# A two-image transformer kernel: output weights centred on chip for three normalisations, and another front for the second layer

## The chip, the cores and the metric

The kernel runs on all 8 cores of one Trainium2 chip. The batch of 16 images is split, two images to a core, and the cores run the same program without talking to each other. The metric is the device time in microseconds (us) of the slowest core. TensorE is called PE here, VectorE DVE, ScalarE ACT, GpSimd POOL, and SP is the engine that issues most of the DMAs.

## The reference

Each image gives 16 image tokens (patches of 16 x 16 with four shifted copies, normalised and projected to 192) and is joined with 128 text tokens: 144 tokens of width 192. Four residual steps follow, each with its own layer normalisation in front:

```
h = concat(tok(x), txt)
h = h + causal_attention(LN(h)) @ Wp0 + bp0                     # layer 0, 12 heads
h = h + (attention with a top-2 LoRA gate)(LN(h)) @ Wp1 + bp1   # layer 1, 8 LoRA experts
h = h + differential_attention(LN(h)) @ W_out                   # layer 2
h = h + (shared + top-2 of 8 SwiGLU experts)(LN(h))             # layer 3
LN(h) = (h - mean(h)) / sqrt(var(h) + 1e-5)                     # no weights in it
```

In layer 1 the gate's softmax over 8 experts picks two; their probabilities weigh the rank-16 LoRA parts that are added to q, k and v. A tie in a top-2 goes to the lower index. In layer 2, as the batch axis of the inner attention is the head axis here, the kernel computes per-token attention between heads. Matrix products are in fp32, or in fp32 split in two fp32r halves (layer 3).

## The kernel before, in words

A core holds its 2 x 144 = 288 tokens as columns. The residual stream `h` is kept transposed, `[96 rows, 2 halves of the width, 288 columns]`, so every product has the model width on the partitions. Nothing is scheduled by a planner: each engine's program is written out by hand in order, and semaphores join them. What stands in an engine's program behind a wait stays behind it.

The stages, in time order: patch tokens (0 to 24 us), layer 0 attention (to 52.7), its output projection and the residual (L1287, L799), the second normalisation, the layer 1 front (gate, LoRA, projections, keys), layer 1 attention (to 93.9), projection and residual, the third normalisation, layer 2 ("mix", L1298 to L1322), the fourth normalisation, and 27 blocks of the expert layer (L1392 to L1411), then the output.

A normalisation in layers 1 and 2 is written as follows (helpers `layernorm` at L1080 on PE and L690 on DVE, `square` at L436 on ACT):

1. DVE adds projection, bias and `h` (L799, `residual`), two instructions per image.
2. PE multiplies `h` with a matrix of 1/192 (L1084), which leaves the mean on every row; DVE subtracts it (L696) and has `xc`.
3. ACT squares `xc` (L439), one half of the width at a time; PE sums the squares of each token by six narrow products (L1091).
4. DVE takes the inverse root by a bit trick and nine tiny steps (L592 to L600); PE spreads it over the rows (L1076), DVE multiplies (L704) and has `y`.

Between these steps PE runs fillers, bf16 products of no use (`keep_clock`, L986): 5 after the mean, 9 (in layer 2: 6) before the spread, 4 after it. The fourth normalisation (L1359 to L1371) does the same on the stream in another split, 128 + 64 rows, copied first from PSUM into `h3` (L533, L912). There the sum `h + o @ W_out` is built in PSUM banks 6 and 7: products of `h` with a 0/1 matrix `to_ab` (L1095, L1099) stand in the third normalisation, the products with `w_mix` (L1322) in the mix stage.

The layer 1 front on PE (L1214 to L1239): gate logits (L1220), LoRA down (L1224), three of four projections (L1110), the transpose of the choice `disp_x` (L1231), the last projection, one filler, the LoRA up products (L1116), values (L1128), first scores (L1144). DVE meanwhile makes the choice (`top2`, L706 to L729, and L811), multiplies it with the LoRA part (L815), masks the keys (`kbd`, L825) and scales half of the queries (L829). ACT copies the choice out of PSUM (L483), and the keys (L486).

SP issues all weight loads in a fixed order, POOL splits the expert weights of the first five experts into halves and waits once, at L380, for `adrep_ready`.

Of the kernel before, what the change touches and what calls it, by code (L numbers as in the profile page):

```python
# [28 lines left out]
T = TI + TT  # L29
# [42 lines left out]
MEAN_BANKS = [7, 2]  # L72
VALUE_BANKS = [4, 6]
SPREAD_BANK = [6, 6, 3]
# [7 lines left out]
def program(nc, a, out):  # L82
    ctx = ExitStack()
    with ctx:
# [14 lines left out]
        w_out = [sb(f"w_out{l}", [R, C, D]) for l in range(2)]  # L99
        w_mix = sb("w_mix", [R, C, DA + 2 * DB])  # L100
        to_ab = sb("to_ab", [R, C, DA + 2 * DB])
        b_out = sb("b_out", [R, 2, C])
# [52 lines left out]
        o = sb("o", [R, C, N])  # L155
        disp_x = sb("disp_x", [TR, NT, NE, RANK])
        disp_s = sb("disp_s", [128, N])
# [4 lines left out]
        cmp1, cmp2 = (sb(n, [TR, NT, NE, NE]) for n in ("cmp1", "cmp2"))  # L162
# [9 lines left out]
        def part(n_rows, first, pattern=None, **sizes):  # L172
# [31 lines left out]
        h3 = part(128, 8640, c=2, n=N)  # L204
# [29 lines left out]
        proj_done, h3_copied = sem("proj_done"), sem("h3_copied")  # L234
        logits_done, gate_sub, gate_exp = sem("logits_done"), sem("gate_sub"), sem("gate_exp")
        down_lora, disp_ready, disp_done, disp_sb, ad_ready, adrep_ready = (
            sem(n) for n in ("down_lora", "disp_ready", "disp_done", "disp_sb", "ad_ready", "adrep_ready"))
# [12 lines left out]
        b_done, b_half, out_ready, stored = sem("b_done"), sem("b_half"), sem("out_ready"), sem("stored")  # L250

        layer = [[(w_out[0], "w_out0"), (b_out, "b_out")],
# [6 lines left out]
        loads = [16 * (len(layer[l]) + len(biases[l])) for l in range(3)]  # L259
# [58 lines left out]
        def _(sp):  # L318
# [16 lines left out]
            for l in range(3):  # L335
                if l:
                    raw_in(l - 1)
                for t, n in layer[l]:
                    if t.shape[0] == R + 1:
                        sp.dma_start(t[0:R], a[n][0:R]).then_inc(ld_l[l], 16)  # L340
                    else:
                        sp.dma_start(full(t), a[n]).then_inc(ld_l[l], 16)
                for t, n in biases[l]:
                    sp.dma_start(t[R:R + 1, 0], a[n][R:R + 1, 0]).then_inc(ld_l[l], 16)
            for e in range(2, E1):
                sp.wait_ge(w_split, e - 1)
                raw_in(e)
            sp.wait_ge(out_ready, 1)
            sp.dma_start(out[0:DA], o_ab[:, 0]).then_inc(stored, 16)
            sp.wait_ge(out_ready, 2)  # L350
            sp.dma_start(out[DA:D], o_ab[0:DB, 1]).then_inc(stored, 16)
# [4 lines left out]
        def _(pool):  # L356
# [4 lines left out]
            mem(full(y), 1.0)  # L361
            mem(rbc[:, :, :, 128:T], 1.0)
# [47 lines left out]
        def _(act):  # L410
# [61 lines left out]
            for l in range(2):  # L472
                if l == 1:
                    square(l)
# [3 lines left out]
                    for dst, src in ((wa_hi[:, e], raw_a[:, e % 2]), (wb[:, e], raw_b[:, e % 2]),  # L478
# [3 lines left out]
                    act.wait_ge(disp_done, 1)  # L482
                    copy(full(disp_s), ps[:, 7, 32:32 + N]).then_inc(disp_sb, 1)  # L483
                    act.wait_ge(k_done, 3)
                    for b in range(G):
                        copy(k[:, :, image(b)], ps[0:R, 2:4, image(b)]).then_inc(k_ready, 1)  # L486
                    act.wait_ge(q_done, 3)
                    nc.scalar.mul(q[:, 0], ps[0:R, 0, 0:N], QSCALE[l]).then_inc(q_ready, 1)
                exp_a(l, 0, 0)
# [29 lines left out]
            def mix_output(i):  # L519
                for c in range(C):  # L520
                    act.wait_ge(av_sum, C * i + c + 1)
                    copy(o[:, c, i * TR:(i + 1) * TR], ps[0:R, 2 * i + c, 0:TR]).then_inc(mix_out, 1)
# [10 lines left out]
            copy(h3[:, 0], ps[:, 6, 0:N]).then_inc(h3_copied, 1)  # L533
            for c in range(2):
                act.wait_ge(xc_done, 2 * 3 + c + 1)
                fn(sq[:, c], xc3[:, c], ACT.Square).then_inc(sq_done, 1)
# [29 lines left out]
            for j in range(NJ):  # L566
# [3 lines left out]
                for e, first in SPLIT_AT.items():  # L570
                    if 0 <= j - first < JE:
                        weights(e, j - first)
                        if j - first == JE - 1:
                            weights(e, JE)

# [961 lines left out]
```

## Time and profile before

| | us |
|---|---|
| median of 2 runs | 207.54 (206.14 and 208.95) |
| the profiled execution, time | 204.79 |
| its span on the slowest core (core 3) | 203.0 |
| spans of the 8 cores | 199.6 to 203.0 |
| busy, core 3 | PE 190.2, DVE 142.8, ACT 73.7, POOL 44.6 |

The time of the profiled execution is its span plus 1.8 us around it. A busy PE is partly fillers: L986 makes 28.9 us of the 190.2. The chain of waits, followed back from the last instruction, gives PE 68% of the span, DVE 17%, DMA 7%, ACT 3%. Where the chain lists a line on PE, PE went from one instruction to the next with nothing to wait for; fillers in that list are a sign that the useful work behind them may have been waiting for another engine, or that it could have begun earlier. A row of the chain gives the start, the time it took on the chain, and the line with the number of instructions (one fp32 product is two records on PE).

### The profile page before, as it was taken

What the parts mean: (1) busy time and instruction counts of PE and PEld (TensorE: products, weight loads), DVE (VectorE), ACT (ScalarE), POOL (GpSimd) and SP (SyncE); (2) the same over time, 40 slices, a digit from 0 to 9 for tenths busy, and PEclk for the clock granted to TensorE, in tenths of its full rate; (3) what the DMA queues carried; (4) which work ended last, traced back from release to release, by engine and by line L of the source; (5) the groups of instructions that cost most, each with busy time, mean ns of one, the idle gap of its engine ahead of it and who ended that gap; (6) DMA issues with size and microseconds to landing.
All of it is one profiled execution on the core that took longest, in us unless ns stands there. A gap on an engine that the chain in (4) does not pass through costs nothing.

```text
span 203.0 us, 3780 instructions; the slowest of 8 cores (199.6 to 203.0 us)
## 1 busy us (share of the span) xinstructions
PE 190.2 (94%) x1414; PEld 150.2 (74%) x1414; DVE 142.8 (70%) x369; ACT 73.7 (36%) x242; POOL 44.6 (22%) x95
## 2 busy tenths in 40 slices
PE   7985999999999999989999999989999999999992
PEld 2452566766856665667668899856899999999991
DVE  0865368797546578793569999826868996998573
ACT  2110235872014245950122011021626745673330
POOL 4000009999900499910000000000000000000000
PEclk9998799999999999999999999999999999999999
DMA  6999997061400065160000000000000235000001
GB/s 148 263 307 251 263 287 182 10 213 43 175 0 0 0 213 171 46 210 8 0 0 3 0 0 3 0 0 3 0 2 5 80 139 210 0 0 0 3 0 44
DMA packets 7591, 16.64 MB, mean 82 GB/s; under 512 B 1524, under 2 KB 2740, under 8 KB 7574
## 3 DMA queue, kind: packets, MB, share of 16 engines
q1 hardware_dynamic: 7158, 16.22, 27.2%
q10 hardware_dynamic: 416, 0.20, 0.4%
q8 instruction: 11, 0.18, 0.3%
q14 instruction: 6, 0.05, 0.1%
HBM read 16.19 MB, written 0.22 MB: 81 GB/s over the span
## 4 chain that ended last, share of the span: by engine, by line
PE 68%; DVE 17%; DMA 7%; ACT 3%; SPq 2%; issue 2%; DVEq 0%
DMA work<-in_wtok 7%; PE ps L986 6%; PE ps L1392 3%; PE ps L1396 3%; PE ps L1395 3%; PE ps L1394 3%; PE ps L1313 3%; PE ps L1393 3%; PE ps L1144 3%; PE ps L1298 3%; PE ps L1128 2%; PE ps L1207 2%; PE ps L1040 2%; PE ps L1287 2%; DVE work L312 2%; PE ps L1305 2%
## 5 line engine op out<-in xcount | busy, mean ns | idle before, releaser
L986 PE MATMUL ps<-filler 128*128 128x512 bf16 x100 | 28.9, 412 | 2.0 <-POOL ones_d L360 1.3
L451 ACT ACTIVATE work<-ps,nmax 128x128 f32<-128x128 f32 (+1 forms) x48 | 18.4, 527 | 9.0 <-DVE nmax L746 9.0
L546 ACT ACTIVATE work<-ps 128x288 f32<-128x288 f32 x27 | 11.0, 412 | 24.4 <-PE ps L1396 24.4
L986 PEld LDWEIGHTS ps<-filler 128*128 128x128 bf16 x100 | 10.0, 106 | 12.8 <-issue 4.3
L1392 PE MATMUL ps<-y_hi,wa_hi 128*128 128x288 f32 x54 | 16.6, 307 | 0.4 <-DVE work L929 0.4
L927 DVE TENSOR_TENSOR work<-work,ps 128x288 f32<-128x288 f32 x24 | 10.9, 453 | 8.1 <-ACT work L546 7.2
L1396 PE MATMUL ps<-y_lo,wb 128*128 128x288 f32 x54 | 15.9, 295 | 0.0
L1395 PE MATMUL ps<-y_hi,wb 128*128 128x288 f32 x54 | 15.9, 294 | 0.0
L1393 PE MATMUL ps<-y_lo,wa_hi 128*128 128x288 f32 x54 | 15.9, 294 | 0.0
L1394 PE MATMUL ps<-y_hi,wa_lo 128*128 128x288 f32 x54 | 15.9, 294 | 0.0
L383 POOL TENSOR_TENSOR wb<-raw_b,wb 64x192 fp32r<-64x192 f32 x20 | 11.3, 599 | 13.3 <-DVE adrep L818 13.0
L929 DVE TENSOR_TENSOR work<-work,ps 128x288 f32<-128x288 f32 x27 | 12.2, 453 | 1.1 <-DVE work L927 0.2
L933 DVE TENSOR_TENSOR hid_lo<-work,hid_hi 128x288 fp32r<-128x288 f32 x27 | 12.2, 452 | 0.1
L552 ACT CAST hid_hi<-work 128x288 fp32r<-128x288 f32 x27 | 11.5, 425 | 1.1 <-DVE work L929 1.1
L451 ACT ACTIVATION_READ_ACCUMULATOR work<-ps,nmax 128x1 f32 x48 | 11.8, 246 | 0.0
L1313 PE MATMUL ps<-const,work 96*96 96x96 f32 x120 | 11.2, 249 | 0.3 <-DVE work L312 0.3
L372 POOL TENSOR_TENSOR wa_lo<-raw_a,wa_hi 128x192 fp32r<-128x192 f32 x20 | 11.3, 597 | 0.5 <-POOL wb L383 0.2
L1313 PEld LDWEIGHTS ps<-const,work 96*96 96x96 f32 x120 | 10.7, 165 | 0.6 <-DVE work L312 0.5
L1392 PEld LDWEIGHTS ps<-y_hi,wa_hi 128*128 128x128 f32 x54 | 10.1, 187 | 0.6 <-DVE work L929 0.6
L394 POOL CAST wa_hi<-raw_a 128x384 fp32r<-128x384 f32 x8 | 4.2, 523 | 27.8 <-DVE work L669 27.3
L1393 PEld LDWEIGHTS ps<-y_lo,wa_hi 128*128 128x128 f32 x54 | 10.2, 188 | 0.0
L1394 PEld LDWEIGHTS ps<-y_hi,wa_lo 128*128 128x128 f32 x54 | 10.2, 188 | 0.0
(268 smaller groups left out, 454.7 us busy)
## 6 DMA issues: line engine op xcount, KB each, us to landing
raw_a<-in_wgu_a SPq DMA_DIRECT2D x9, 384.0 KB, 3.3
raw_b<-in_wgu_b SPq DMA_DIRECT2D x9, 384.0 KB, 4.1
work<-in_wtok SPq DMA_DIRECT2D x5, 576.0 KB, 10.2
raw_d<-in_wdn SPq DMA_DIRECT2D x9, 288.0 KB, 4.4
w_qkv<-in_w_qkv SPq DMA_DIRECT2D x3, 432.0 KB, 13.2
work<-in_tok_x SPq DMA_DIRECT2D x1, 480.0 KB, 3.7
w_out<-in_w_out SPq DMA_DIRECT2D x2, 144.0 KB, 12.0
lora_b<-in_lora_b SPq DMA_DIRECT2D x1, 288.0 KB
```

The costliest lines, as they stand in the source:

```text
L372: tt(wa_lo[:, s, n, f], raw_a[:, r, n, f], wa_hi[:, s, n, f].bitcast(F32), ALU.subtract)
L451: ins = fn(pa[:, b, hh // HC, 0:KEYS[l], hh % HC], src, ACT.Exp, bias=nmax[:, b, hh:hh + 1], accum_out=total[:, b, hh:hh + 1])
L552: copy(hid_hi[:, j % 4], u_hid[:, j % 4]).then_inc(hidhi_ready, 1)
L929: tt(u_hid[:, i], (t_hid if e else s_hid)[:, i], ps[:, up_bank, 0:N], ALU.mult).then_inc(up_used, 1)
L933: tt(hid_lo[:, j % 4], u_hid[:, j % 4], hid_hi[:, j % 4].bitcast(F32), ALU.subtract)\
L986: mm(ps[:, bk, :], full(filler), filler[:, :].unsqueeze(1).to_broadcast([128, 4, 128]), start=True, stop=True)
L1313: ins = mm(ps[0:R, 2 * i + c, 0:TR], prod[i][:, b * D + c * R:b * D + (c + 1) * R], ident[0:TR, 0:TR], start=b == 0, stop=b == terms - 1)
L1392: mm(dst, wa_hi[:, s, n, cols], y_hi[:, 0], start=True, stop=False)
L1393: mm(dst, wa_hi[:, s, n, cols], y_lo[:, 0], start=False, stop=False)
L1394: mm(dst, wa_lo[:, s, n, cols], y_hi[:, 0], start=False, stop=False)
L1395: mm(dst, wb[:, s, n, cols], y_hi[:, 1], start=False, stop=False)
L1396: mm(dst, wb[:, s, n, cols], y_lo[:, 1], start=False, stop=True).then_inc(done, 1)
```

## The change

- Centring by the weights: since a mean over the width is linear, ACT subtracts from each row of the output weights its own mean (`centre`, new; into `w_c`). The product with `w_c` is then already centred, and DVE adds it to the centred `xc` of the layer before in one instruction per image. The mean products, the two subtractions and the bias operand go; the output bias becomes row 97 of `w_out`, loaded by four single-row DMAs of 96 separate elements. The `b_out` load goes.
- The uncentred stream is still needed: after layer 0 by four products with `w_out` (`uncentred`) and one DVE add into `h`; after layer 1 directly in PSUM banks 6 and 7 (products with `to_ab`, a copy `to_b` and `w_out[1]`) in the third normalisation.
- In the mix stage the centred stream is built in banks 0 and 1: three products of `to_ab` with `xc` stand before the first `mix_project`, and `w_c` takes the place of `w_mix`. The uncentred products with `w_mix` (four) stand in the fourth normalisation. `h3` and its copies go; ACT squares from PSUM.
- Fillers: 5+9+4 become 0+9+4 (layer 1), 5+6 become 1+4+3 (layer 2), 5+9+4 become 1+6+4 (layer 3).
- The expert layer adds to banks 6 and 7 that hold the residual already; the output is copied from there, the 64-row part first, the 128-row part by ACT.
- Layer 1 front: logits in three banks, each half of the width as soon as its `y` is there; `top2` with a subtraction and a threshold (`before` times -2^-30) for comparison, equality, product and sum; the last step writes the wide `disp_x` at once; ACT copies the LoRA part instead of the choice; keys are masked straight from PSUM, and ACT copies them for the tail afterwards.

```diff
-            def layernorm(l, src, centred, normed, n_rows):
-                tokens = [image(b) for b in range(G)] if l < 3 else [slice(0, N)]
-                for n, part_of in enumerate(tokens):
-                    dve.wait_ge(mean_done, G * l + n + 1)
...
-                        ins = tt(centred[:, c, part_of], src[:, c, part_of], mean, ALU.subtract)
...
+            def layernorm(l, centred, normed, n_rows):
                 dve.wait_ge(var_done, l)
...
             def square(l):
+                for b in range(G):
+                    act.wait_ge(xc_done, 2 * l + b + 1)
+                    fn(sq[0:R, :, image(b)], xc[:, :, image(b)], ACT.Square).then_inc(sq_done, 1)
+
+            def centre(l, w, width):
+                act.wait_ge(ld_l[l], loads[l])
                 for c in range(C):
-                    act.wait_ge(xc_done, 2 * l + c + 1)
-                    fn(sq[0:R, c], xc[:, c], ACT.Square).then_inc(sq_done, 1)
+                    n_rows = rows(c) if l < 2 else R
+                    fn(w_c[0:n_rows, c, 0:D], w[0:n_rows, c, 0:D], ACT.Identity, scale=-1.0 / D,
+                       accum_out=w_mean[0:n_rows, c:c + 1]).then_inc(w_summed, 1)
+                act.wait_ge(w_summed, C * (l + 1))
+                for c in range(C):
+                    n_rows = rows(c) if l < 2 else R
+                    fn(w_c[0:n_rows, c, 0:width], w[0:n_rows, c, 0:width], ACT.Identity,
+                       bias=w_mean[0:n_rows, c:c + 1]).then_inc(w_centred, 1)
...
                 spread(l, 0)
+                centre(l, w_out[l], D)
                 spread(l, 1)
             square(2)
+            centre(2, w_mix, DA + 2 * DB)
...
             def residual(l):
-                dve.wait_ge(ld_l[0], loads[0])
                 for b in range(G):
                     dve.wait_ge(proj_done, G * l + b + 1)
-                    for c in range(C):
-                        ins = stt(h[:, c, image(b)], ps[0:R, bank(b, c), 0:T], b_out[:, l, c:c + 1], h[:, c, image(b)],
-                                  ALU.add, ALU.add)
-                    ins.then_inc(h_ready, 1)
+                    tt(xc[:, :, image(b)], ps[0:R, bank(b, 0):bank(b, C), 0:T], xc[:, :, image(b)], ALU.add)\
+                        .then_inc(xc_done, 1)
...
             def layernorm(l):
-                for b in range(G):
-                    pe.wait_ge(h_ready, G * l + b)
+                if l == 1:
+                    uncentred(0)
+                else:
+                    pe.wait_ge(ld_l[2], loads[2])
+                    pe.wait_ge(h_ready, 2)
+                    mm(ps[:, 7, 0:N], full(to_b), h[:, 1, :], start=True, stop=False)
                     for c in range(C):
-                        ins = mm(ps[0:R, MEAN_BANKS[b], 0:T], ones_d[0:R, 0:R], h[:, c, image(b)], start=c == 0,
-                                 stop=c == C - 1)
-                    ins.then_inc(mean_done, 1)
-                keep_clock(5, 3)
...
+                        mm(ps[0:DB, 7, 0:N], w_out[1][0:rows(c), c, DA:D], o[0:rows(c), c, :], start=False, stop=False)
+                    keep_clock(1, 2)
...
                 if l == 2:
-                    mm(ps[:, 7, 0:N], to_ab[:, 1, DA:], h[:, 1, :], start=True, stop=False)
-                    keep_clock(6, 0)
-                    spread_rs(l, ps[:, SPREAD_BANK[l], R:R + N], R)
                     for c in range(C):
                         mm(ps[:, 6, 0:N], to_ab[:, c, 0:DA], h[:, c, :], start=c == 0, stop=False)
+                    for c in range(C):
+                        mm(ps[:, 6, 0:N], w_out[1][0:rows(c), c, 0:DA], o[0:rows(c), c, :], start=False, stop=False)
+                    keep_clock(4, 2)
+                    spread_rs(l, ps[:, SPREAD_BANK[l], R:R + N], R)
+                    keep_clock(3, 0)
                     return
...
+            pe.wait_ge(mix_out, C)
+            for bk, first, last in ((0, 0, DA), (1, DA, DA + 2 * DB)):
+                for c in range(C):
+                    if bk == 0 or c == 1:
+                        mm(ps[:, bk, 0:N], to_ab[:, c, first:last], xc[:, c, :], start=c == bk, stop=False)
+            pe.wait_ge(w_centred, C * 3)
             mix_project(0, 0)
...
-            pe.wait_ge(h3_copied, 1)
-            mm(ps[:, 0, 0:N], full(ones_d), h3[:, 0], start=True, stop=False)
-            pe.wait_ge(h_ready, 2 + 2 * G)
-            mm(ps[:, 0, 0:N], ones_d[0:DB], h3[0:DB, 1], start=False, stop=True).then_inc(mean_done, 1)
-            keep_clock(5, 3)
+            for c in range(C):
+                mm(ps[0:DB, 7, 0:N], w_mix[:, c, DA:DA + DB], o[0:R, c, :], start=False, stop=False)
+            keep_clock(1, 2)
...
             ins.then_inc(var_done, 1)
-            keep_clock(9, 3)
+            for c in range(C):
+                mm(ps[:, 6, 0:N], w_mix[:, c, 0:DA], o[0:R, c, :], start=False, stop=False)
+            keep_clock(6, 2)
             spread_rs(3, ps[:, 2, 0:N], 128)
...
-                tt(full(cmp1), other, own, ALU.is_gt)
-                step(tt(full(cmp2), other, own, ALU.is_equal))
-                step(tt(full(cmp2), full(cmp2), full(before), ALU.mult))
+                dve.wait_ge(tie_ready, 1)
+                step(tt(full(cmp1), other, own, ALU.subtract))
+                step(stt(full(cmp1), full(cmp1), DIFF_SCALE, full(before), ALU.mult, ALU.is_gt))
                 first_blocks(0)
-                step(tt(full(cmp1), full(cmp1), full(cmp2), ALU.add))
...
                 if l == 1:
+                    dve.wait_ge(k_done, 3)
                     for b in range(G):
-                        dve.wait_ge(k_ready, 2 + b)
                         for m in range(2):
-                            ins = ts(kbd[:, :, m, image(b)], k[:, :, image(b)], parity[:, m:m + 1], None, ALU.mult)
+                            ins = ts(kbd[:, :, m, image(b)], ps[0:R, 2:4, image(b)], parity[:, m:m + 1], None, ALU.mult)
...
+                for c in range(C if l < 2 else 0):
+                    sp.dma_start(w_out[l][R:R + 1, 0, c * R:(c + 1) * R], a["b_out"][:, l, c].unsqueeze(0),
+                                 allow_slow_non_contiguous=True)\
+                        .then_inc(ld_l[l], 16)
```

## Rows read from the trace of the kernel before

**Rows 1.** The page: busy us, share of the span, instructions.
```profile
PE 190.2 (94%) x1414; PEld 150.2 (74%) x1414; DVE 142.8 (70%) x369; ACT 73.7 (36%) x242; POOL 44.6 (22%) x95
```
**Rows 2.** Windows: stretch, length, busy us of each engine, clock, DMA share, GB/s.
```profile
61.50:71.40 9.90, 9.66 (x50) 6.75 (x50) 5.90 (x21) 3.84 (x9) 2.70 (x5) 1.00 0.00 0
```
**Rows 3.** Chain of waits, second normalisation: start us, us, engine, line, count.
```profile
52.70 2.04 PE ps L1287 x16
...
57.27 0.96 PE ps L1091 x12
58.24 1.97 PE ps L986 x9
...
60.48 0.86 PE ps L986 x4
61.48 1.16 PE ps L1220 x12
```
**Rows 4.** Chain of waits, layer 1 front.
```profile
63.71 2.92 PE ps L1110 x12
...
68.16 1.07 PE ps L1116 x4
...
69.68 1.31 DVE work L825 x2
...
71.41 0.39 PE ps L986
```
**Rows 5.** DVE timeline, layer 1 front: start, us, line, operation, forms.
```profile
65.10 0.35 DVE L726 TENSOR_TENSOR cmp<-cmp 96x192 f32<-96x192 f32 x1
...
70.91 0.44 DVE L829 TENSOR_SCALAR q<-ps 96x288 f32<-96x288 f32 x1
```
**Rows 6.** Chain of waits, third normalisation.
```profile
93.93 1.97 PE ps L1287 x16
...
99.98 1.30 PE ps L986 x6
...
101.63 1.00 PE ps L1099 x4
102.63 5.82 PE ps L1298 x24
```
**Rows 7.** Chain of waits, end of the mix and fourth normalisation.
```profile
123.04 2.28 PE ps L1313 x24
...
132.72 0.47 PE ps L1322 x2
...
136.28 1.10 PE ps L1366 x12
137.38 2.05 PE ps L986 x9
...
140.59 1.66 PE ps L1375 x12
```
**Rows 8.** Chain of waits, start of the experts and the end.
```profile
144.92 0.47 DVE work L929
145.43 0.40 PE ps L1392
...
199.19 0.45 DVE work L971
```
**Rows 9.** ACT timeline: last spread of layer 1, first two silus.
```profile
90.85 0.37 ACT L469 COPY rbc<-ps 96x256 f32<-96x256 f32 x1 [0.67 <-PE ps L1192]
...
144.31 0.71 ACT L546 ACTIVATE work<-ps 128x288 f32<-128x288 f32 x2
```
**Rows 10.** Windows, early: the clock and the loads.
```profile
20.00:22.00 2.00, 2.00 (x12) 0.81 (x9) 0.42 (x2) 0.39 (x2) 0.00 (x0) 0.50 1.07 312
...
36.00:38.00 2.00, 2.00 (x16) 1.19 (x15) 1.74 (x3) 1.42 (x9) 1.92 (x5) 1.00 0.01 4
```
**Rows 11.** The page, DMA queue: packets, MB, share of 16 engines' time.
```profile
q1 hardware_dynamic: 7158, 16.22, 27.2%
```

More of the change, by code:

```diff
@@ L258, in program @@
         biases = [[], [(w_gate, "w_gate"), (w_qkv[1], "w_qkv1")], []]
-        loads = [16 * (len(layer[l]) + len(biases[l])) for l in range(3)]
+        loads = [16 * (len(layer[l]) + len(biases[l]) + (1 if l == 2 else C)) for l in range(3)]
         def bank(b, n):
@@ L361, in _ @@
             mem(full(y), 1.0)
+            mem(full(o), 1.0)
+            mem(full(to_b), 0.0)
             mem(rbc[:, :, :, 128:T], 1.0)
@@ L473, in _ @@
                 if l == 1:
+                    act.wait_ge(ld_l[1], loads[1])
+                    nc.scalar.mul(full(before), full(before), -TIE).then_inc(tie_ready, 1)
                     square(l)
@@ L532, in _ @@
             act.wait_ge(proj_done, 2 * G + 1)
[L533 to L536, printed above, removed]
+            fn(sq[:, 0], ps[:, 0, 0:N], ACT.Square).then_inc(sq_done, 1)
+            act.wait_ge(xc_done, 2 * 3 + 1)
+            fn(sq[:, 1], xc3[:, 1], ACT.Square).then_inc(sq_done, 1)
             for c in range(2):
@@ L574, in _ @@
                             weights(e, JE)
+            act.wait_ge(down_done, NJ)
+            copy(o_ab[:, 0], ps[:, 6, 0:N]).then_inc(out_ready, 1)
         @block.vector
@@ L1286, in _ @@
                         for i in range(C):
-                            ins = mm(ps[0:R, bank(b, c), 0:T], w_out[l][:, i, c * R:(c + 1) * R], o[:, i, image(b)],
-                                     start=i == 0, stop=i == C - 1)
+                            ins = mm(ps[0:R, bank(b, c), 0:T], w_c[0:rows(i), i, c * R:(c + 1) * R],
+                                     o[0:rows(i), i, image(b)], start=i == 0, stop=i == C - 1)
                     ins.then_inc(proj_done, 1)
-            pe.wait_ge(ld_l[2], loads[2])
             layernorm(2)
@@ L1320, in mix_project @@
                 pe.wait_ge(mix_out, C * i + c + 1)
-                for bk, first, last in ((6, 0, DA), (7, DA, DA + 2 * DB)):
-                    ins = mm(ps[:, bk, cols], w_mix[:, c, first:last], o[:, c, cols], start=False,
+                for bk, first, last in ((0, 0, DA), (1, DA, DA + 2 * DB)):
+                    ins = mm(ps[:, bk, cols], w_c[0:R, c, first:last], o[0:R, c, cols], start=False,
                              stop=i == NT - 1 and c == C - 1)
@@ L1343, in _ @@
             sum_values(1, 0)
+            pe.wait_ge(mix_out, C)
+            for bk, first, last in ((0, 0, DA), (1, DA, DA + 2 * DB)):
+                for c in range(C):
+                    if bk == 0 or c == 1:
+                        mm(ps[:, bk, 0:N], to_ab[:, c, first:last], xc[:, c, :], start=c == bk, stop=False)
+            pe.wait_ge(w_centred, C * 3)
             mix_project(0, 0)
```

151 lines of the change are left out of this document (83 added, 68 removed).

## The prediction

> **What bounds the kernel now.** I read the busy shares first: PE is busy for 94% of the span [rows 1]. That does not say that its work binds, since fillers count as busy. So I read the chain of waits, in order of time, over the stretches that the change touches, then the timelines of DVE and ACT there. What is to be seen:
>
> In the second normalisation the projection ends at 54.74 (52.70 + 2.04) and the gate logits begin at 61.48 [rows 3]. The chain runs through PE nearly everywhere: even where DVE takes the inverse root, the chain goes through nine fillers (58.24 to 60.21), which end after DVE. The third is the same from 95.90 (93.93 + 1.97) to 102.63 [rows 6], the fourth from 133.19 (132.72 + 0.47) to 140.59 [rows 7]. So in each I count the **instruction stream of PE** before and after, and ask whether DVE and ACT keep ahead of it. In the layer 1 front PE is busy 9.66 of 9.90 us [rows 2], mostly with real products; up to 69.23 it waits for nobody, then for the keys.
>
> Prices: an fp32 product 288 columns wide takes 2.92 / 6 = 0.487 us [rows 4], a filler 1.30 / 6 = 0.217 [rows 6], a 288-wide DVE instruction out of PSUM 0.44, a 192-wide DVE step 0.35 [rows 5], an ACT copy of 256 columns 0.37 [rows 9].
>
> **Second normalisation.** Gone are the mean products, their five fillers and the subtractions; new on PE are four 288-wide products (1.95). Then as before the variance (0.96), nine fillers (1.97), spread (60.48 - 60.21 = 0.27), four fillers (0.86) [rows 3]. From 54.74 that ends at 60.75. The logits of the first half no longer wait for the second half of `y`, so they start there: 0.73 earlier. Cover: DVE adds the last image by 55.2, ACT has squared it by 55.7, both before PE ends the four products at 56.69. DVE then adds 576 columns into `h`: not in the trace, between 0.75 (twice the columns of 0.44 without a second start) and 0.9, so to 57.6 at latest; the variance ends at 57.65. I take nothing for it; were it 0.3 longer it would cost 0.3.
>
> **Layer 1 front.** The choice loses two 192-wide steps and a spread, about 0.8 on DVE, but the first of the instructions it feeds on PE stands behind three projections that PE is still busy with. On the path: 0. The same holds for the copy of the LoRA part in place of the choice, for the three banks and for ACT's new order. Keys: today the first up products end at 69.23 (68.16 + 1.07), ACT copies until 69.68, two masks take 1.31, then the queries 0.44, and the scores' filler starts at 71.41 [rows 4, 5]. After: two masks from PSUM at 0.44 end at 70.1 in today's time, the queries wait for the second up products (68.16 + 1.95 = 70.11) and end at 70.6. PE is then the later one: after 70.11 it has three value products 192 wide (0.325 each), to 71.08. Gain 0.33, bounds 0.2 and 0.4; the full DVE gain of 0.8 is cut off by PE. ACT's copy of 576 columns comes later, and is needed only by the second scores, a value group later.
>
> The rows on these masks: 0.655 each from SBUF (1.31 / 2), 0.44 for the same width from PSUM [rows 4, 5], with POOL working in this stretch (2.70 us) [rows 2]. A rule speaks against the move: by the Trainium skill, VectorE: DVE Perf Modes, "Mode 2×_2P", an fp32 instruction with one SBUF source can read over both ports at double rate, and one with a PSUM source cannot. By it the masks would lose rather than gain; the sum would be about 0.2 lower. This trace does not agree with it here, and the rows decide.
>
> **Third normalisation.** From 95.90 on PE: three products 1.46, a filler 0.22, variance 0.96, four products 1.95, four fillers 0.87, spread 0.35 (101.63 - 101.28), three fillers 0.65: 6.46 against 6.73 [rows 6]. Gain 0.27. The change could give more here, for the root would be ready about 1 us before PE turns to the spread; seven products where there were three take it.
>
> **Mix stage.** Three new 288-wide products (1.46) stand in front of the first `mix_project`. From 123.04 the chain is on PE to the end of the stage [rows 7], with two short waits for ACT's copies that come after sums and hide nothing of it. Cost 1.46, in full. If PE had slack that the modelled ends hide, less, down to 0.
>
> **Fourth normalisation.** From 133.19: two products 0.97 and a filler 0.22, then the variance at 134.38, against 136.28: 1.90 won. After the variance two products and six fillers, 2.27, against 2.05: 0.22 lost [rows 7]. Gain 1.68. Cover: ACT squares from PSUM (0.4) while DVE copies the other half (0.44), then squares that (0.4): 134.3, so only just in time. Each further 0.1 there costs 0.1.
>
> **Expert layer.** The choice before the first block has one step less, 0.35 at most; but the silu that the block needs ends at 144.67 at the earliest (144.31 + half of 0.71) [rows 9], so the block moves from 144.92 to about 144.77 and PE with it [rows 8]. Gain 0.15, bounds 0 and 0.35. The 27 blocks are unchanged.
>
> **End.** After 199.19 [rows 8] DVE has two instructions in place of three, ACT copies the large part beside them, and the two stores are issued one after the other as before, the larger one now last. 0, bounds -0.2 and +0.2.
>
> **Centring on ACT.** Per layer four instructions of 192 to 256 columns at some 0.37 and two reads of an accumulator, not in the trace in this form: between 1.6 and 2.5 us. In layer 1 they stand ahead of the last spread, which today starts at 90.85 [rows 9]; with them it ends by 93.2, and it is needed after the last values at 93.93. Layer 0 leaves more room, layer 2 more still. 0; beyond 3.1 us each further one costs its own length.
>
> **Sum:** 0.73 + 0.33 + 0.27 - 1.46 + 1.68 + 0.15 = 1.70 us. The profiled execution took 204.79 (span 203.0 and 1.8 around it), so it would be 203.1. The median shown is 207.54, of 206.14 and 208.95, so the profiled execution was a quick one. Less 1.7 the median is 205.8, and the middle one of all three times, 206.14, is 204.4. I take the middle of these two, **205.1**.
>
> **Rivals.**
> - *The products are hidden.* PE's stream is not what sets the normalisations, only the chain variance, root, spread is, and the mix products fit into its waits. For it: half of these instructions are fillers. Against: the chain goes through the fillers and not through the root's steps, so the root is done before them. Gain 1.70 + 1.46 + 1.0 (third normalisation) = 4.2, that is 202.6 by the middle of the times. Chance 0.15.
> - *The gains are eaten.* The fourth normalisation is set by copy, square and handovers instead of PE and gives 0.7 instead of 1.68, the second is held by DVE's wide add and gives 0.3, the mix cost stays. Sum about 0.3: 206.5. For it: both covers have 0.1 us to spare. Against: every duration in them is from a row. Chance 0.20.
> - *Slower: the bias loads.* The output biases come as four loads of 96 elements of 4 bytes, in SP's queue ahead of expert weights, and ACT now waits for all loads of layer 1 ahead of its square, that is by about 55.2. Today the first loads are in before 36 [rows 10], 19 us earlier. A mean packet of the queue costs 0.272 x 16 x 203.0 / 7158 = 0.123 us [rows 11]. Spread over 16 engines the 384 elements are 3 us; all on one engine they are 47 us, and ACT and everything behind it would be 28 us late: 233. It decides from 0.05 us an element on one engine. Against: `b_out` today is 96 pieces too and holds up nothing. Chance 0.04. By the Trainium skill, DMA: Bandwidth & Descriptors, "Why a DMA increments its semaphore by 16 and not by 1", a dimension of 96 is split over 16 engines, which speaks against this rival; no run here shows the split.
>
> The clock stays out of the cases: it fell to 0.50 at 20 to 22 us [rows 10], after PE had waited for loads, and no new wait of PE of that kind arises.
>
> **Chances and range.** Forecast 0.61, hidden 0.15, eaten 0.20, loads 0.04. About 2% (4 us) is what a measurement can tell from no change. Faster by over 2%: the hidden case, and 0.06 of the forecast's, as the sum may be 1 us larger and two runs lie 2.8 us apart: 0.21. Slower by over 2%: the loads and 0.01 of scatter: 0.05. Within: 0.74. The forecast's own range is 203.1 to 206.8; with the first two rivals and the scatter of the runs it is 202.4 to 207.4.
>
> **What would show it.** In the new profile: logits 6.0 us after the end of layer 0's projection (6.7 now); scores' filler 0.3 earlier against the up products; L1298's successor 6.5 after the projection; some 1.5 more between the first sum of values of the second token group and the last mix product; the variance of the fourth normalisation 1.2 us after that product. Wrong would be a PE wait ahead of a variance or a projection, or an ACT wait for a load.

## The result and the profile after

Over all executions on one chip the changed kernel took 208.9 us in the median (207.42 the lowest, 11 executions) and the kernel before 206.01 (203.04 the lowest, 10). The ratio of after to before is **1.0192 [1.0129, 1.0255]**: slower by about 2%. In some executions of any kernel here the cores of one die show a lower granted clock and the time is some per cent longer; the ratios in this text leave such executions out, the medians do not. The forecast of 205.1 (202.4 to 207.4) missed. The profiled execution took 207.47 us.

The page of after says, in the same columns as [rows 1], and then one digit per fortieth of the span for TensorE's granted clock:

```profile
span 205.7 us, 3777 instructions; the slowest of 8 cores (198.2 to 205.7 us)
...
PE 192.2 (93%) x1409; PEld 152.7 (74%) x1409; DVE 140.2 (68%) x351; ACT 78.7 (38%) x260; POOL 45.3 (22%) x97
...
PEclk9999999999999999999999999975999999999998
```

DVE is 2.6 us less busy, as the change says. That PE is 2 us busier is not the change's work but that of the dip (75) at two thirds of the span: where no clock falls, in `qkv2_96` below, PE is busy for 189.1 us, 1.1 less than before. The cores differ too; span and mean granted clock of two of them:

```profile
core 0: 205.7 us, clock 0.981
...
core 6: 204.7 us, clock 0.982
```

All run the same program. Before, all eight lay within 199.6 to 203.0. The metric is the slowest core, so I cut each core's PE timeline at the same landmarks (us):

| stretch | before, all cores | after |
|---|---|---|
| layer 0's projection to the first logits | 8.93 | 8.22 to 9.91 |
| logits to the first scores | 10.25 | 9.61 on 5 cores, 9.88 on core 4, 11.29 on core 3, 12.97 on core 6 |
| projection of layer 1 to the first product of the mix | 8.71 | 8.71 |
| first mix product to the last | 30.25 | 31.70 |
| last mix product to the router | 7.88 | 6.77, on core 0 9.87 |
| first expert product to DVE's end | 58.33 | 57.86 |

The mix row comes out as forecast (1.45 more). The third normalisation gains nothing where 0.27 was forecast, and the fourth 1.11 instead of 1.68 even where the clock holds. In the last row ACT has taken over a copy behind DVE's end; to the end of the span it is 0.1 longer than before. The first row went the wrong way on seven of eight cores, and two stretches vary from core to core. Here is the first on core 0, in the chain of waits, beside [rows 3] of before:

```profile
53.53 1.95 PE ps L1108 x8
55.48 0.95 PE ps L1125 x12
...
60.01 0.45 PE ps L1100 x3
...
61.32 0.95 PE ps L1256 x12
```

The projection (L1322) ends at 53.53 and the logits (L1256) start at 61.32, 7.8 us later; the forecast was 6.0. The four new products (L1108) cost the 1.95 us forecast, and the variance (L1125) follows at once. The spread (L1100) is late. DVE's timeline says why:

```profile
56.65 0.44 DVE L626 TENSOR_SCALAR rs<-var 96x3 int32<-96x3 int32 x1
...
59.44 0.51 DVE L633 SCALAR_TENSOR_TENSOR rs<-rt,rs 96x3 f32<-96x3 f32 x1
```

These are steps of the inverse root on three columns. Where POOL rests such a step takes 0.16 us and the nine of them 1.70. Here most take 0.26 to 0.51 and the nine 3.50; on six other cores they take 2.9 to 3.6. In POOL's timeline the split of the third expert's weights now stands beside them, after a wait of 8.59 us for a load (in brackets: the idle time before it and what ended it):

```profile
56.11 0.50 POOL L410 CAST wa_hi<-raw_a 128x384 fp32r<-128x384 f32 x1 [8.59 <-DMA raw_d<-in_wdn]
```

Before, POOL did this at 46 to 55 us, ahead of the root (core 3, where the root begins at 58.28):

```profile
48.76 0.50 POOL L394 CAST wa_hi<-raw_a 128x384 fp32r<-128x384 f32 x1 [0.17 <-POOL wb L383]
```

The eighth core is a control inside the same run. On core 4 POOL begins the third expert at 54.72, but there the root is already at its last two steps: the nine take 1.90, and the stretch to the logits is 8.22, the lowest of the table.

The load is late for two reasons. One is that SP, which issues it, stood still. In SP's timeline the second number is how long the issue held SP, in after and then in before:

```profile
22.82 11.48 SPq L349 DMA_DIRECT2D w_mix<-in_w_mix  x1
```
```profile
21.05 0.50 SPq L342 DMA_DIRECT2D w_mix<-in_w_mix  x1
```

That alone moves little, since before SP had time to spare here: the third expert's last load, `raw_d`, is issued at 43.9 instead of 40.8. The larger part comes behind the issue. The time from issue to landing, after (core 0) and then before (core 3):

```profile
DMA to landing us min/median/max: 12.2/12.2/12.2
```
```profile
DMA to landing us min/median/max: 4.3/4.3/4.3
```

Over all cores it is 11.2 to 12.4 us, against 4.3 to 5.4. What stands ahead of `w_mix` and of this load in the queue is, on the page's list of DMA issues:

```profile
w_qkv<-in_w_qkv SPq DMA_DIRECT2D x1, 436.5 KB
```

Before it had 432 KB, 96 rows; the 97th row of this tile is used by nobody, as layer 2 has no bias. The cause is a condition in the diff that is not in the cut shown above, and that the forecast gave no cost:

```diff
-                    if t.shape[0] == R + 1:
+                    if t.shape[0] == R + 1 and l < 2:
```

It decides whether of a tile of 97 rows only the first 96 are loaded in this DMA. With the condition the QKV weights of layer 2 come as 97 rows. By the Trainium skill, DMA: Bandwidth & Descriptors, "Why a DMA increments its semaphore by 16 and not by 1", a transfer is spread over the largest number of engines up to 16 that divides its slowest dimension: 16 for 96 rows, but one for a prime like 97. The trace agrees. Its DMA records have 97 packets of 4608 bytes, one for each row of this tile: on core 0 they run from 31.9 to 51.8 us, never more than two at a time. Before, the 96 packets of core 3 run from 29.3 to 35.2, up to ten at a time. In after, behind the 97, from 53.1 to 55.7 us, the trace has 24 packets of the third expert's three loads, again one after the other; POOL begins at 56.11. So a share of each of these loads waited behind the 97 rows. That SP stood because this one stream drained slowly is inferred.

On core 6 the late root has a second price. Its PE timeline, and then two windows (busy us of PE, PEld, DVE, ACT, POOL; the clock; DMA share; GB/s):

```profile
55.30 2.10 PE L1010 MATMUL ps<-filler 128*128 128x512 bf16 x9
...
58.62 0.45 PE L1100 MATMUL ps<-const,rs 96*96 96x96 f32 x3 [1.21 <-DVE rs L633]
...
62.77 5.47 PE L1146 MATMUL ps<-y,w_qkv 97*96 97x288 f32 x12
```
```profile
58.00:62.00 4.00, 3.38 (x22) 2.63 (x23) 2.82 (x11) 0.58 (x2) 3.92 (x10) 0.85 0.00 0
62.00:66.00 4.00, 4.00 (x10) 2.42 (x9) 2.11 (x6) 2.15 (x5) 0.50 (x1) 0.50 0.00 0
```

PE runs its nine fillers, waits 1.21 us for the root, and a little later its granted clock falls from 1.00 (2.4 GHz) to 0.50 (1.2 GHz). Twelve projection records take 5.47 us; before they take 3.08 in the same timeline (2.92 in the chain, [rows 4]).

On core 0 a similar fall comes in the fourth normalisation, this time with PE busy throughout. Chain and windows:

```profile
136.66 2.22 PE ps L1408 x4
138.88 2.56 PE ps L1010 x6
```
```profile
136.00:138.00 2.00, 2.00 (x9) 1.70 (x10) 1.10 (x7) 0.00 (x0) 0.00 (x0) 0.59 0.00 0
138.00:140.00 2.00, 2.00 (x6) 0.70 (x6) 0.32 (x3) 0.00 (x0) 0.00 (x0) 0.50 0.04 8
```

Two products and six fillers (L1408, L1010) take 4.78 us where the forecast had 2.27. The whole stretch is 9.87 us instead of the 6.77 of the other cores, 3.1 more on the slowest core.

### The profile page after: what moved, and what is told of

Same layout as the page of the kernel before. It is cut to its first block, busy times and chain, and to the rows that moved or that the text cites. A ratio compares the mean times of both kernels' runs of the same rounds, so it can differ in the third digit from the quotient of the medians.

```text
span 205.7 us, 3777 instructions; the slowest of 8 cores (198.2 to 205.7 us)
## 1 busy us (share of the span) xinstructions
PE 192.2 (93%) x1409; PEld 152.7 (74%) x1409; DVE 140.2 (68%) x351; ACT 78.7 (38%) x260; POOL 45.3 (22%) x97
## 4 chain that ended last, share of the span: by engine, by line
PE 69%; DVE 16%; DMA 6%; ACT 3%; SPq 3%; issue 1%; DVEq 0%
DMA work<-in_wtok 6%; PE ps L1010 5%; PE ps L1432 3%; PE ps L1436 3%; PE ps L1435 3%; PE ps L1434 3%; PE ps L1433 3%; PE ps L1347 3%; PE ps L1332 3%; PE ps L1180 3%; PE ps L1164 3%; PE ps L1243 2%; PE ps L1064 2%; SPq L330 2%; PE ps L1322 2%; DVE work L319 2%
## 5 line engine op out<-in xcount | busy, mean ns | idle before, releaser
L1010 PE MATMUL ps<-filler 128*128 128x512 bf16 x85 | 27.7, 445 | 1.7 <-POOL ones_d L374 1.3
L1010 PEld LDWEIGHTS ps<-filler 128*128 128x128 bf16 x85 | 9.3, 114 | 12.5 <-issue 7.0
L955 DVE TENSOR_TENSOR work<-work,ps 128x288 f32<-128x288 f32 x27 | 12.2, 454 | 1.1 <-ACT work L577 0.2
L959 DVE TENSOR_TENSOR hid_lo<-work,hid_hi 128x288 fp32r<-128x288 f32 x27 | 12.2, 452 | 0.1
L388 POOL TENSOR_TENSOR wa_lo<-raw_a,wa_hi 128x192 fp32r<-128x192 f32 x20 | 11.2, 591 | 0.5 <-POOL wb L399 0.2
L776 DVE TENSOR_REDUCE nmax<-ps 128x4 f32<-128x512 f32 (+1 forms) x12 | 8.6, 720 | 2.7 <-PE ps L1180 1.6
## 6 DMA issues: line engine op xcount, KB each, us to landing
w_qkv<-in_w_qkv SPq DMA_DIRECT2D x1, 436.5 KB
w_out<-in_w_out SPq DMA_DIRECT2D x2, 144.0 KB, 10.8
```

The lines of the kernel that those rows point to most:

```text
L955: tt(u_hid[:, i], (t_hid if e else s_hid)[:, i], ps[:, up_bank, 0:N], ALU.mult).then_inc(up_used, 1)
L959: tt(hid_lo[:, j % 4], u_hid[:, j % 4], hid_hi[:, j % 4].bitcast(F32), ALU.subtract)\
L1010: mm(ps[:, bk, :], full(filler), filler[:, :].unsqueeze(1).to_broadcast([128, 4, 128]), start=True, stop=True)
```

## The experiments

My first theory was the named rival's: the biases as separate elements hold up the queue. The rival theories were the 97-row load and the fewer fillers. Every ratio below is to the kernel before, on the same chip; the runs were made on three chips.

### Biases as whole rows; and five fillers

`row_bias` loads each output bias as one row of 192 contiguous elements (cut: the count of loads and the host's layout of `b_out` follow):

```diff
-                for c in range(C if l < 2 else 0):
-                    sp.dma_start(w_out[l][R:R + 1, 0, c * R:(c + 1) * R], a["b_out"][:, l, c].unsqueeze(0),
-                                 allow_slow_non_contiguous=True)\
-                        .then_inc(ld_l[l], 16)
+                if l < 2:
+                    sp.dma_start(w_out[l][R:R + 1, 0], a["b_out"][:, l]).then_inc(ld_l[l], 16)
```

> The changed kernel, with one edit: the two output biases come as one contiguous row of 768 bytes each, instead of four loads of 96 separate elements. Theory (loads): the separate elements hold the DMA queue up; with rows SP no longer stands 11 us at the load of w_mix, the third expert's weights are issued near 39 us and not 41 to 46, POOL's third expert starts near 49 us and not 54 to 58, the nine steps of the root in the second normalisation take 1.9 us on every core instead of 3.0 to 3.5 on most, and the logits follow the end of layer 0's projection by 6.0 to 6.3 us (7.8 in the changed kernel). Time 1.5 to 3 us below the changed kernel. Rival (clock only): the lateness of POOL costs nothing, the loss is the clock's fall in the fourth normalisation; then the time stays within 0.7 us of the changed kernel.

Measured: 208.89 us, 1.0079 [1.0015, 1.0144]. SP and POOL, as above:

```profile
21.18 12.13 SPq L349 DMA_DIRECT2D w_mix<-in_w_mix  x1
```
```profile
54.57 0.50 POOL L408 CAST wa_hi<-raw_a 128x384 fp32r<-128x384 f32 x1 [6.49 <-DMA raw_d<-in_wdn]
```

SP still stands for 12.13 us and POOL is as late. The separate elements are not the cause.

`row_fill5` is `row_bias` with `keep_clock(5, 2)` in place of `keep_clock(1, 2)` ahead of the variance of the fourth normalisation.

> As row_bias, and in the fourth normalisation five fillers instead of one ahead of the variance. Theory (clock): with one filler the clock falls to half there on some core in some runs, so the slowest core pays 3 to 4 us; with five it doesn't, at a price of 0.9 us on each core. Then no core shows a half clock between 130 and 145 us, and the time is 0 to 1.5 us below row_bias. Rival: the fall there was chance and not due to the fillers; then the time is 0.9 us above row_bias.

Measured: 207.95 us, 1.0094 [1.0029, 1.0159]. No core's clock falls in the fourth normalisation, but three fall at 60 to 68 us. The two intervals overlap, so no gain is shown; the other loss is still there.

### The changed kernel with POOL held back; the kernel before with the element loads

`pool_later` leaves the late load and keeps POOL from the third expert until the root is done:

```diff
+                if e == PAUSED:
+                    pool.wait_ge(rs_ready, 1)
```

> The changed kernel with its separate bias elements, but POOL starts its third expert only when the root of the second normalisation is done. The loads stay late. Theory (POOL beside the root): the nine steps of the root take 1.8 to 1.9 us on every core, logits 6.0 to 6.3 us after layer 0's projection, time 1 to 2.5 us below the changed kernel. Rival (PE or ACT is what is late there): the steps stay at 0.3 to 0.5 us each and the time does not move.

Measured: 204.04 us, 0.9898 [0.9829, 0.9968]. POOL's timeline, and then the chain:

```profile
57.09 0.50 POOL L410 CAST wa_hi<-raw_a 128x384 fp32r<-128x384 f32 x1 [10.71 <-DVE rs L635]
```
```profile
52.40 1.95 PE ps L1110 x8
...
58.39 0.96 PE ps L1258 x12
```

The normalisation takes 5.99 us from projection to logits on all cores, against 7.8 on core 0 of after, and no clock falls in the front, with the loads as late as ever (`raw_d` lands 11.2 to 12.8 us after its issue). So it is not the lateness of the load that costs, but **POOL beside the root**. POOL is now beside the choice instead, and the front takes 10.15 instead of 9.61. The fourth normalisation still lost its clock on three cores.

`before_tiny` adds the four 96-element loads to the kernel before, into a tile that nobody reads (cut: the tile and the count of loads).

```diff
+                for c in range(C if l < 2 else 0):
+                    sp.dma_start(w_x[l][R:R + 1, 0, c * R:(c + 1) * R], a["b_out"][:, l, c].unsqueeze(0),
+                                 allow_slow_non_contiguous=True)\
+                        .then_inc(ld_l[l], 16)
```

> The kernel before with only the four bias loads of 96 separate elements added, into a tile that nobody reads; nothing else is changed. Theory (loads): SP stands several us at a load of layer 2, the third expert's weights land 5 to 10 us later, POOL runs beside the root of the second normalisation, and the time is 1 to 2.5 us above the kernel before. Rival: SP and POOL are later but nothing follows; within 0.7 us of the kernel before.

Measured: 207.19 us, 0.9906 [0.9838, 0.9974], so no slower at all. The issue of `w_mix` held SP for 0.42 us, and POOL reached the third expert in time, at 46.22:

```profile
22.33 0.42 SPq L343 DMA_DIRECT2D w_mix<-in_w_mix  x1
```

The ratio lies a per cent below 1 though nothing was saved, which says how far an interval here can be trusted: effects under 1% are read from stages, not from the ratio. It also lowers what `pool_later` shows by its ratio, made on the same chip: it removes the loss, and a gain over the kernel before is not shown.

### The 97-row load, both ways

`qkv2_96` is the changed kernel with the condition taken back:

```diff
-                    if t.shape[0] == R + 1 and l < 2:
+                    if t.shape[0] == R + 1:
```

> The changed kernel, but the load of w_qkv for layer 2 takes 96 rows again, as before the change, not all 97 (the 97th row is read by nobody). The separate bias elements stay. Theory (97 rows): this load is what holds the queue up; SP then stands under 2 us at w_mix instead of 11 to 13, POOL's third expert begins near 47 us, the root of the second normalisation takes 1.8 to 1.9 us, the logits follow layer 0's projection by 6.0 to 6.3 us, and the clock stays up between 58 and 68 us. Time 203 to 205 us, 1 to 1.5% below the kernel before. Rival (the number of loads, or the load of to_b and its wait): SP still stands at w_mix and the time stays near 208.

Measured: 205.61 us, **1.0009 [0.9956, 1.0062]**. All eight clocks are 0.995 or more, the spans 199.3 to 201.7. SP, a late step of the root, and the chain:

```profile
23.29 0.48 SPq L349 DMA_DIRECT2D w_mix<-in_w_mix  x1
```
```profile
58.64 0.16 DVE L633 SCALAR_TENSOR_TENSOR rs<-rt,rs 96x3 f32<-96x3 f32 x1
```
```profile
54.17 1.95 PE ps L1108 x8
...
60.16 0.95 PE ps L1256 x12
```

The hold, the slow root and the waits are gone, and with them the whole loss: 54.17 to 60.16 is 5.99 us, the 6.0 of the forecast. `raw_d` lands 4.3 to 6.0 us after its issue again. The expected 1 to 1.5% below the kernel before did not come; the part on the terms says why.

`before_qkv2_97` gives the kernel before nothing but that load:

```diff
-                    if t.shape[0] == R + 1:
+                    if t.shape[0] == R + 1 and l < 2:
```

> The kernel before with one edit: w_qkv of layer 2 is loaded with all 97 rows. Theory (97 rows): the change's loss on its own: SP stands 10 us or more at w_mix, POOL's third expert begins at 54 to 56 us, the root steps take 0.3 to 0.5 us, PE waits for the root and the clock falls to half on some cores between 58 and 68 us. Time 2 to 4 us above the kernel before. Rival: in the kernel before nothing depends on it, within 0.7 us.

Measured: 214.59 us in the median of six executions, 208.43 the lowest; the ratio is **1.0439 [1.0280, 1.0597]**. SP, POOL and the chain of core 2:

```profile
21.02 12.50 SPq L342 DMA_DIRECT2D w_mix<-in_w_mix  x1
```
```profile
55.09 0.50 POOL L394 CAST wa_hi<-raw_a 128x384 fp32r<-128x384 f32 x1 [7.83 <-DMA raw_d<-in_wdn]
```
```profile
61.93 2.06 PE ps L1220 x12
...
66.11 4.23 PE ps L1110 x12
```

One condition reproduces the chain of causes in the other kernel: the root's nine steps take 2.5 to 3.6 us, the logits (L1220) 2.06 instead of 1.16 [rows 3] and the projections 4.23 instead of 2.92 [rows 4], at half clock. The front is 13.4 to 13.5 us on three cores. The ratio is larger than that of the changed kernel, but it rests on few executions. By the profiled ones the price is the same: the slowest core takes 206.6 us instead of 203.0, and 205.7 in after instead of 201.7 in `qkv2_96`.

This run also separates the two reasons of the late load. On core 2 `raw_d` is issued at 41.1, hardly later than in the kernel before (40.8), and lands 14.0 us after that instead of 4.3. So it is the wait in the queue behind the 97 rows that moves POOL, and not the stand of SP.

`before_pool_late` has the loads of before, in time, and only makes POOL late:

```diff
+                if e == PAUSED:
+                    pool.wait_ge(proj_done, 2)
```

> The kernel before, its loads untouched, but POOL starts its third expert only when layer 0's projection is done, so that it runs beside the second normalisation. Theory (POOL beside the root): the root's steps take 0.3 to 0.5 us instead of 0.16, PE waits 1 us or more for it, the clock falls on some cores, time 1.5 to 4 us above the kernel before. Rival (it is the late loads themselves): steps and time as in the kernel before.

Measured: 213.36 us in the median of four executions, 208.82 the lowest; there is no ratio. SP, POOL and a step of the root:

```profile
22.08 0.43 SPq L342 DMA_DIRECT2D w_mix<-in_w_mix  x1
```
```profile
53.77 0.50 POOL L394 CAST wa_hi<-raw_a 128x384 fp32r<-128x384 f32 x1 [6.07 <-PE ps L1289]
```
```profile
58.19 0.51 DVE L597 TENSOR_TENSOR rt<-rt,var 96x3 f32<-96x3 f32 x1
```

With SP in order and only POOL moved, the root is slow, the stretch to the logits is 10.65 on all cores (8.93 before), and the front 13.5 on three of them. Together with `pool_later` this **shows** the middle of the chain of causes from both sides: POOL beside the root is enough for the slow root, PE's wait and the fallen clock, and without it a late load does nothing there. What no run separates is whether the clock falls through PE's wait: none covered the slow root with more fillers.

### The fourth normalisation's clock, and a better version

`qkv2_96_fill5` is `qkv2_96` with five fillers ahead of the variance.

> As qkv2_96, with five fillers instead of one ahead of the variance of the fourth normalisation. Theory (clock): in qkv2_96 some cores fall to half clock for about 2 us near 134 us, which costs the slowest of them 1 us or more; with five fillers none does, at 0.9 us on every core. So the time is within 0.5 us of qkv2_96, with less scatter. Rival (no link between fillers and clock): 0.9 us slower.

Measured: 205.94 us, 0.9999 [0.9923, 1.0074]. The fourth normalisation is 7.63 on all cores (6.77 with one filler), as the extra fillers cost what they last. `qkv2_96` had no fall in its profile, so there was nothing to win there.

The next three start from `qkv2_96`. `n3_no_fill` takes the four fillers ahead of the spread out of the third normalisation (`keep_clock(4, 2)` at L1133). `n4_fill_moved` keeps the seven fillers of the fourth but puts four ahead of the variance and three behind:

```diff
-            keep_clock(1, 2)
+            keep_clock(4, 2)
...
-            keep_clock(6, 2)
+            keep_clock(3, 2)
```

`n34_both` does both.

> qkv2_96 with the four fillers between the last products and the spread of the third normalisation taken out. Theory (PE's stream binds there): in qkv2_96 the root is ready 0.9 to 1.0 us before PE turns to the spread, so the normalisation gets shorter by 0.86 us (projection's start to layer 2's first product 7.85 instead of 8.71 us) on each core, and the time by about as much, if the clock holds. Rival (something else is late): 8.71 stays. Rival (clock): 7.85, but half clock on some core after 100 us and a longer time.

Measured: 204.4 us, 0.9949 [0.9907, 0.9990]. The third normalisation takes 7.84 instead of 8.71 on all cores. On cores 0 and 1 the clock falls in the fourth (8.46 and 8.41 instead of 6.77).

> qkv2_96 with three fillers of the fourth normalisation moved from behind the variance to ahead of it (1 + 6 become 4 + 3). PE's stream is as long as before, so the last mix product to the router's first stays at 6.8 us on a core at full clock. Theory (clock): the fillers ahead keep the clock up around 134 us, so fewer cores run below full clock than in qkv2_96 and the slowest core is 0 to 1 us faster. Rival: no difference in either.

Measured: 204.89 us, 0.9957 [0.9918, 0.9996]. The fourth normalisation takes 6.96 on all cores, 0.19 more than with the fillers behind, with no fall in it. (The profiled execution took 215.75 us: core 0 ran at half clock from 19 to 53 us, ahead of these stages.)

> Both edits. If they add up: 0.86 us off each core against qkv2_96 and a clock as in n4_fill_moved; the time 1 to 2 us below the kernel before, 0.990 to 0.996 of it. If the third normalisation without fillers costs the clock later, n34_both is no faster than n4_fill_moved.

Measured: the ratio is **0.9917 [0.9858, 0.9976]**, the lowest of the four made from `qkv2_96`. The median of all its executions is 211.8 and the lowest 202.15. As `before_tiny`, which saves nothing, read 0.9906, the ratio does not show a gain over the kernel before; the stages do, some 1.4 us on a core whose clock holds (0.7 of `qkv2_96` and 0.87 less 0.19 from the fillers). Chain:

```profile
93.91 1.97 PE ps L1321 x16
...
99.82 0.97 PE ps L1132 x4
100.79 0.25 PE ps L1100 x3
101.69 5.95 PE ps L1331 x24
```

From the projection's end at 95.88 the mix starts after 5.81 us instead of 6.73 [rows 6]: the spread (L1100) goes directly behind the last of the seven products, with no filler between and no wait.

The clock over all profiled executions of this study, by core:

| | cores whose clock fell to 0.50 |
|---|---|
| at 58 to 68 us, POOL beside the root (after, row_bias, row_fill5, before_qkv2_97, before_pool_late) | 15 of 40 |
| there, POOL elsewhere (the other eight) | 0 of 64 |
| fourth normalisation, one filler ahead of its variance (after, row_bias, pool_later, qkv2_96, n3_no_fill) | 7 of 40 |
| there, four or five fillers (row_fill5, qkv2_96_fill5, n4_fill_moved, n34_both) | 0 of 32 |
| there, kernels of before (5 and 9 fillers) | 1 of 32 |

The first pair is a cause undone and redone; the cause is POOL beside the root. The second is a count with few falls in it: it supports the link between fillers and clock, and does not prove it.

## Why the prediction was wrong, point by point

**The step that failed** is the one that costed the loads. It looked at what the diff adds to SP's queue, the four element loads, and gave them a rival; of the load of layer 2's QKV weights, which grew by a row, it said nothing, so it was costed at nothing. Its rows came one after the other from 32 to 52 us, and the third expert's weights behind them landed 12.2 us after their issue instead of 4.3. That moved POOL by about 8 us, from 46 to 55 us onto 53 to 63. With it 1.0192, without it 1.0009. The slower rival had the right queue and the wrong load, and the wrong path out of it: ACT waited for no load there; the price came through POOL and DVE.

**"The clock stays out of the cases"** failed next. It rested on there being no new wait of PE. The cover of nine fillers for the root was taken from a trace in which POOL rested at that time, and I named no cost for the loss of that cover. It was lost: over the five runs with POOL beside the root PE waited 1.1 to 1.9 us on 38 of 40 cores, and on 15 of them, behind waits of 1.2 to 1.9, the clock fell afterwards, at up to 3.4 us of front (9.61 to 12.97). The signs of being wrong named a wait of PE ahead of a variance or a projection; it came ahead of the spread. In the fourth normalisation the change has four fillers fewer ahead of the variance, and the forecast gave that no price in clock; the count above supports one and does not prove it.

**The terms** can be held against `qkv2_96`, where nothing disturbs them. The chain of its core 2, third and fourth normalisation:

```profile
92.19 1.97 PE ps L1322 x16
...
100.85 5.96 PE ps L1332 x24
...
132.44 0.69 PE ps L1356 x4
133.13 1.11 PE ps L1399 x4
134.24 0.32 PE ps L1010
134.56 1.02 PE ps L1404 x12
135.59 1.17 PE ps L1408 x4
136.75 1.30 PE ps L1010 x6
...
139.21 1.66 PE ps L1415 x12
```

The third begins at 94.16, the end of layer 1's projection, and ends at L1332, 6.69 us later; the fourth lasts from the last mix product (L1356, 132.44) to the router (L1415, 139.21), 6.77 us.

| step | forecast | measured |
|---|---|---|
| second normalisation | -0.73 | -0.75 (6.74 to 5.99) |
| logits to the up products | 0 | -0.30 |
| up products to the scores' filler | -0.33 | -0.33 (3.25 to 2.92) |
| layer 1 attention | 0 | +0.21 |
| third normalisation | -0.27 | -0.04 (6.73 to 6.69) |
| mix stage | +1.46 | +1.50 |
| fourth normalisation | -1.68 | -1.10 (7.87 to 6.77) |
| expert start | -0.15 | -0.11 |
| experts, end | 0 | +0.20 |
| sum | -1.70 | -0.7 |

- *Second normalisation:* right with its steps; the wide add of DVE kept ahead, as argued.
- *Logits:* forecast as nothing, gained 0.30. The logits in three banks take 0.95 instead of 1.16 [rows 3], which is 0.21 of it; the transposes of the choice take 0.25 instead of 0.34, which is the rest.
- *Keys:* right, 0.33. One pair of masks from PSUM takes 0.94, that is 0.47 each against 0.655 [rows 4], so the rule of the Trainium skill, VectorE: DVE Perf Modes, "Mode 2×_2P", that would have made them lose does not decide here (columns as in [rows 5]):

```profile
67.55 0.94 DVE L850 TENSOR_SCALAR work<-ps,const 96x288 f32<-96x288 f32 x2 [1.17 <-PE ps L1152]
```

That "this trace does not agree with it" was said too broadly. In layer 0 of the kernel before, while POOL waits, the same kind of instruction reads 512 columns out of SBUF in 0.47 us, where a copy of 512 out of PSUM takes 0.67; that agrees with the double rate. The 0.655 was taken with POOL at work, so DVE beside POOL was in this trace already:

```profile
27.35 0.47 DVE L669 TENSOR_SCALAR work<-k,const 96x512 f32<-96x512 f32 x1
```

- *Third normalisation:* right mechanism, mis-sized. Its seven products cost 3.65, 0.52 each and not 0.487 as six projections in a row do, which eats 0.23. The remark that the root is ready about 1 us ahead was right: `n3_no_fill` took the four fillers out and won 0.87 on all cores.
- *Mix stage:* right. The three products are not hidden, and with them falls the rival that gave 202.6.
- *Fourth normalisation:* the largest mis-sized term. The covers held: PE waits for nobody between the last mix product and the variance. But my count began at 133.19 in [rows 7], 0.47 into the last mix product, where ACT's copy ends the chain's piece; the product itself lasts 0.69, so 0.22 was missing. The two products of L1399 take 1.11 instead of 0.97 and the filler 0.32 instead of 0.22. So the variance (L1404) starts 2.12 us after the start of that product and not 1.66 (0.47 + 1.19); against 3.56 before it won 1.44 and not 1.90. Behind it two products and six fillers lose 0.34 and not 0.22.
- *Layer 1 attention and end:* +0.21 and +0.20. The second lies at the edge of its bound. For the first I have only an argument, ACT's work for the centring beside it; no run separates it.

So even without the load the sum was nearer to the rival "the gains are eaten" (0.3): 0.7 us of gain, which the ratio of 1.0009 cannot tell from none. Taken by spans of cores whose clock never fell, it is 201.2 before (77 cores) and 200.45 with `qkv2_96` (36 cores), 0.75 less.

## What to carry to other kernels

Read in the diff not only which loads are added but which change their **row count**: a load that takes in a 97th row came row by row for 20 us, the loads behind it landed 8 us late, and what pays is whatever the delayed engine then runs beside. A cover made of fillers holds only for the durations that its trace had, so name the engines that rested when it was measured. And on eight cores read every core: a fall of the clock on one of them sets the time.

## What the runs showed of the hardware

- A DMA of 97 rows and 436.5 KB ran for 18 to 20 us with at most two packets at a time; with 96 rows it was 4 to 8 us with 9 to 14 at a time. Loads issued some 20 us after it on the same queue landed 10.8 to 14.5 us after their issue instead of 4.1 to 6.0.
- The next issue on the queue was held for 8.6 to 13.7 us (five runs, 40 cores); with 96 rows it was 0.4 to 1.7.
- Four loads of 96 separate 4-byte elements cost nothing that could be measured (0.9906 [0.9838, 0.9974]).
- DVE steps on three columns take 0.16 us alone and most of them 0.26 to 0.51 beside POOL's casts and subtractions in SBUF; nine in a row take 1.70 alone and up to 3.8.
- A wait of PE of 1.2 to 1.9 us was followed by a fall of the granted clock from 1.00 to 0.50 on 15 of 40 cores; on 23 others of the 40 the wait was 1.1 to 1.7 us and no fall followed. A fall also came with PE busy without a break (136 to 140 us on core 0), and as the slowest of eight cores counts, a fall on one is enough.
